# Variances block by block, masks awaited by piece, and an earlier normalisation in a four-layer graph kernel

## The chip, the cores and the metric

One core of a Trainium2 chip runs the whole program. The metric is device microseconds for one execution; the lower the better. Several timed runs of a kernel are compared by their median.

## The reference, cut to what matters

A graph of 3125 nodes (256 features) and 50000 edges goes through four residual layers, each followed by a layer norm:

```python
x = _layernorm(x + L0(x))     # three graph convolutions
x = _layernorm(x + L1(x))     # one attention:  c = leaky(q[src] + k[dst]); softmax over the edges of dst
x = _layernorm(x + L2(x))     # aggregation, then an MLP 256-1024-1024-256 with norms
x = _layernorm(x + L3(x))     # two attentions with relu
# _layernorm: m = mean, v = var over the 256 features; (x - m) / sqrt(v + 1e-5)
# an attention needs h = x @ W, q = h @ wq, k = h @ wk and, per dst, the greatest q over its sources
```

## The kernel before, in words

The 3125 nodes are NB = 25 blocks of P = 125 rows; five blocks make a group (GB = 5, NG = 5). The graph is held as two dense matrices in DRAM, edge counts (`a_dram`) and open or closed masks (`m_dram`), each 25 blocks of 125 x 3125. The node features `k.xs` stay in SBUF for the whole program. The stages run one after another, and a barrier of all engines stands between them:

- `stage_aggregate` "gcn": three passes of matmuls with the count matrix. The last pass adds to `k.xs` and takes `bn_stats` of each block.
- `stage_project` "p1" and `stage_attention` "t1": the first attention (`finish="res"`).
- `stage_aggregate` "gi": the aggregation of layer 2. Its prelude, class `Split`, first normalises all 25 blocks of `k.xs` on VectorE, then splits each group into a high and a low half (ScalarE makes `copy` and a scaled copy, VectorE one subtraction on 1280 columns), and TensorE's opening takes the first three rings of the matrix, column group by column group, as the groups come. Before it VectorE adds the identity to each ring buffer (`loops`), which needs that buffer's load.
- `stage_mlp`: 25 blocks, a pipeline written out by hand; `out(b)` closes a block on VectorE.
- `stage_project` "p3", `stage_attention` "t3" (`finish="relu"`), and "p4", "t4" (`finish="both"`, with the output).

A projection stage has a norm part (not in p4, whose source is `k.y`): VectorE aggregates 25 statistics with `bn_aggr`, adds epsilon, ScalarE takes roots, VectorE inverts. Then blocks go in steps. In step s VectorE makes the input `xin` of block s (L746 or L1229), TensorE transposes it and, one step later, multiplies it with the weights; two steps later VectorE reads `qk` of the block (L1234), and in p1 also writes `h` (L1237; in p3 and p4 ScalarE copies h). Five steps later, in step c + 5, VectorE takes the maximum of the block's mask plus q into `mx.qmax` (L1250, 625 columns). The first five steps are written out, a hardware loop runs the next twenty, five more are written out. Ahead of the loop VectorE waits until all five pieces of the masks (SyncE issues them first in the stage, five pieces of 781 KB, then five of the counts) are there, because a wait in the loop can't name a piece.

An attention goes over five groups of destinations. In a group ScalarE makes two exponentials per source block c and VectorE their maximum (pairwise, two blocks in an instruction) and the product with the counts, and TensorE multiplies it with `h` (ten instructions per block). In all groups but the last VectorE also takes the maxima of the next group. In t4's last group, which has none, `variances(0)` after block 7, `roots(0)` after 10, `factors(0)` after 11 and `normalise` from block 12 on (two blocks of `k.xs` after each of ten source blocks, on ScalarE) do the layer norm of 20 of the 25 blocks; that is done only there, since only there `out` is given.

Of the kernel before, what the change touches and what calls it, by code (L numbers as in the profile page):

```python
# [17 lines left out]
ALU = mybir.AluOpType  # L18
# [4 lines left out]
P = 125  # L23
# [7 lines left out]
GB = 5  # L31
# [721 lines left out]

class Split:
# [9 lines left out]
    def act(self, act, k, parts):  # L764

        act.wait_ge(self.s_ready, 1)
        root = k.rstd if self.normalise else k.dinv
        act.activation(root[:], root[:] if self.normalise else k.deg1[:], ACT.Sqrt).then_inc(self.s_root, 1)
        for n, out in enumerate(groups_of(parts)):
            act.wait_ge(self.s_given, n + 1)  # L770
            if not self.normalise:
                act.mul(out[:, :, 0:D], self.scratch[n % 2], 1.0 / LO).then_inc(self.s_hi, 1)
                continue
            x = groups_of(k.xs)[n]
# [5 lines left out]
    def dve_first(self, dve, k):  # L780

        if self.normalise:
            for b in range(NB):
                dve.bn_aggr(k.mv[:, b, :], k.stats[:, b, :])
            dve.drain()
            dve.tensor_scalar(k.rstd[:], k.mv[:, :, 1], LN_EPS, None, ALU.add).then_inc(self.s_ready, 1)
            dve.tensor_copy(k.mean[:], k.mv[:, :, 0])
            dve.wait_ge(self.s_root, 1)
            dve.reciprocal(k.rstd[:], k.rstd[:])
        else:  # L790
            dve.tensor_scalar(k.deg1[:], k.deg[:], 1.0, None, ALU.add).then_inc(self.s_ready, 1)
            dve.wait_ge(self.s_root, 1)
            dve.reciprocal(k.dinv[:], k.dinv[:])
            dve.drain()
            dve.tensor_scalar(k.dinv_lo[:], k.dinv[:], LO, None, ALU.mult)
        dve.drain()

    def dve_group(self, dve, k, parts, n):

        if n < NG:  # L800
            if self.normalise:
                for b in range(n * GB, (n + 1) * GB):
                    norm_block(dve, k, blk(k.xs, b), b)
                dve.drain().then_inc(self.s_given, 1)
            else:
                scale = k.dinv_lo[:, n * GB:(n + 1) * GB].unsqueeze(2).to_broadcast([P, GB, D])
                if n >= 2:
                    dve.wait_ge(self.s_lo, (n - 1) * GB)
                dve.tensor_tensor(self.scratch[n % 2], groups_of(k.xs)[n], scale, ALU.mult).then_inc(self.s_given, 1)
# [9 lines left out]
def stage_aggregate(nc, k, name, ring, passes, at_once, ahead, owns, mw=None, then=()):  # L819
# [8 lines left out]
    with ExitStack() as ctx:  # L828
# [32 lines left out]
        with nc.Block() as block:  # L861
# [150 lines left out]
            def _(dve):  # L1012
# [23 lines left out]
                def step(n, s, i):  # L1036
# [18 lines left out]
                    if s >= 2:  # L1055
# [26 lines left out]
                        else:  # L1082
# [3 lines left out]
                            dve.drain()  # L1086

# [51 lines left out]
def stage_project(nc, k, name, mx, source, norm, pw):  # L1139


    with ExitStack() as ctx:
# [14 lines left out]
        with nc.Block() as block:  # L1157
# [56 lines left out]
            def _(dve):  # L1214
                dve.memset(mx.qmax[:], -BIG)
                dve.drain().then_inc(mx.s_max, 1)
# [5 lines left out]
                def step(s, i, it=None):  # L1222
                    if at(s, 0):
                        if not isinstance(s, int) or s >= GB:
# [13 lines left out]
                    if at(s, GB):  # L1238
                        c = s - GB
                        if isinstance(s, int):  # L1240
                            dve.wait_ge(mx.s_mask[c // GB], 16)
                            mask = mx.masks[0:P, c // GB, :, i * P:(i + 1) * P]
                            q = qk[:, c, 0:1]
                        else:
                            mask = mx.masks[0:P, bass.ds(it - 1, 1), :, i * P:(i + 1) * P].rearrange(
                                "p a j n -> p (a j) n")
                            q = qk[:, bass.ds(c, 1), 0]
# [832 lines left out]
```

## Time and profile before

| what | value |
|---|---|
| median of 3 runs | 3155.88 us (3152.77 to 3159.24) |
| the profiled execution | 3155.71 us |
| its span, first to last instruction | 3154.2 us |
| TensorE matmul busy | 89% of the span |
| VectorE busy | 76% |
| ScalarE busy | 48% |
| projections p1, p3, p4 | about 52, 50 and 51 us |
| last group of t1, from about block 5 on | 46 us |
| mean granted TensorE clock | 0.957 of 2.4 GHz |

The span is what the trace covers; the execution's own time is 1.5 us more. Shares are averages over stages with different limits: a stage's own rows say what bounds it.

### The profile page before, as it was taken

What the parts mean: (1) busy time and instruction counts of PE and PEld (TensorE: products, weight loads), DVE (VectorE), ACT (ScalarE), POOL (GpSimd) and SP (SyncE); (2) the same over time, 40 slices, a digit from 0 to 9 for tenths busy, and PEclk for the clock granted to TensorE, in tenths of its full rate; (3) what the DMA queues carried; (4) which work ended last, traced back from release to release, by engine and by line L of the source; (5) the groups of instructions that cost most, each with busy time, mean ns of one, the idle gap of its engine ahead of it and who ended that gap; (6) DMA issues with size and microseconds to landing.
All of it is one profiled execution on the core that took longest, in us unless ns stands there. A gap on an engine that the chain in (4) does not pass through costs nothing. (4 is left out here: it accounts for less than half of the span.)

```text
span 3154.2 us, 53653 instructions
## 1 busy us (share of the span) xinstructions
PE 2799.9 (89%) x14076; PEld 1912.7 (61%) x14077; DVE 2400.3 (76%) x5669; ACT 1510.0 (48%) x2967; POOL 121.6 (4%) x180
## 2 busy tenths in 40 slices
PE   4999999995999999599897979999977999878887
PEld 2444444442666666487784646766755777657775
DVE  5888999995556555799977757777758888588886
ACT  1555566663111111455553236666645556455556
POOL 0000111111000000000000010000000000000001
PEclk9999999997999999799998989999988999989999
DMA  2233334444433332534205521000023332333321
GB/s 70 54 93 93 115 115 133 133 145 155 138 112 122 132 123 81 163 114 127 85 21 187 182 51 20 0 0 0 0 96 110 122 123 62 105 106 117 122 62 41
DMA packets 190297, 302.15 MB, mean 96 GB/s; under 512 B 30857, under 2 KB 166432, under 8 KB 190182
## 3 DMA queue, kind: packets, MB, share of 16 engines
q1 hardware_dynamic: 175814, 249.40, 25.7%
q0 software_dynamic: 14368, 51.37, 4.5%
q8 instruction: 54, 0.88, 0.1%
q14 instruction: 61, 0.50, 0.0%
HBM read 252.71 MB, written 47.98 MB: 95 GB/s over the span
## 5 line engine op out<-in xcount | busy, mean ns | idle before, releaser
L1576 PE MATMUL ps<-h_att,t_p 125*125 125x257 f32 x3750 | 865.0, 389 | 95.4 <-DVE t_p L1523 64.8
L1576 PEld LDWEIGHTS ps<-h_att,t_p 125*125 125x125 f32 x3750 | 704.4, 191 | 248.2 <-DVE t_p L1523 107.7
L1402 ACT ACTIVATE t_e<-t_rrow,q 125x625 f32<-125x625 f32 x375 | 303.5, 809 | 277.7 <-DVE t_p L1523 274.7
L1512 DVE TENSOR_TENSOR t_e<-t_e 125x1250 f32<-125x1250 f32 (+1 forms) x195 | 274.0, 1405 | 70.1 <-ACT t_e L1404 68.3
L1523 DVE SCALAR_TENSOR_TENSOR t_p<-t_e,m_counts 125x625 f32<-125x625 f32 x375 | 298.8, 805 | 28.1 <-PE ps L1576 16.7
L912 PE MATMUL ps<-parts_a,a_ring 125*125 125x512 f16 x1250 | 283.5, 384 | 33.6 <-DVE a_ring L1023 31.9
L1404 ACT ACTIVATE t_e<-t_rrow,q_slope 125x625 f32<-125x625 f32 x375 | 300.3, 801 | 0.0
L549 PE MATMUL ps<-marks,low_hot 125*128 125x504 f16 x1524 | 283.6, 316 | 7.1 <-DVE marks L425 6.8
L425 DVE TENSOR_SCALAR marks<-t_iota,begin,key 125x1050 f16<-125x1050 uint16 x508 | 279.4, 550 | 0.0
L556 PE MATMUL ps<-r_e,dst_hot 125*42 125x257 f32 x1016 | 273.0, 391 | 0.0
L1437 DVE SCALAR_TENSOR_TENSOR m_qmax<-m_masks,q,m_qmax 125x625 f32<-125x625 bf16 x288 | 249.5, 866 | 3.6
L912 PEld LDWEIGHTS ps<-parts_a,a_ring 125*125 125x125 f16 x1250 | 171.2, 138 | 130.1 <-DVE parts_a L815 31.6
L549 PEld LDWEIGHTS ps<-marks,low_hot 125*128 125x128 f16 x1524 | 116.5, 98 | 184.7 <-DVE marks L425 97.6
L469 ACT ACTIVATE f_hilo<-ea 128x250 f16 x255 | 105.3, 413 | 252.7 <-PE ps L531 161.7
L489 ACT ACTIVATE r_e<-ps 125x512 f32 x254 | 151.9, 598 | 53.0 <-PE ps L556 53.0
L530 PE MATMUL ps<-w_hi_e,f_hilo 128*125 128x256 f16 x510 | 136.7, 293 | 42.8 <-DVE f_hilo L402 36.4
L1724 PE MATMUL ps<-mw_hi,m_ut_hi 128*125 128x512 f16 x400 | 154.6, 387 | 11.0 <-ACT m_ut_hi L1804 10.8
L556 PEld LDWEIGHTS ps<-r_e,dst_hot 125*42 125x42 f32 x1016 | 100.4, 118 | 95.7 <-issue 46.4
L1804 ACT ACTIVATE m_ut<-ps,mw_cols 128x125 f32<-128x125 f32 x400 | 145.5, 498 | 21.1 <-PE ps L1715 21.1
L912 PE MATMUL ps<-parts_c,a_ring 125*125 125x512 f16 x625 | 141.4, 384 | 13.5 <-DVE a_ring L1023 13.5
L1724 PE MATMUL ps<-mw_lo,m_ut_hi 128*125 128x512 f16 x400 | 153.1, 383 | 0.0
L402 DVE SCALAR_TENSOR_TENSOR f_hilo<-ea,f_hilo 64x250 f16<-64x250 f16 x255 | 106.5, 418 | 55.3 <-ACT f_hilo L469 47.5
(290 smaller groups left out, 4161.4 us busy)
## 6 DMA issues: line engine op xcount, KB each, us to landing
a_ring<-a_dram SPq DMA_DIRECT2D x100, 781.2 KB, 4.4
m_masks<-m_dram SPq DMA_DIRECT2D x75, 781.2 KB, 6.0
m_counts<-a_dram SPq DMA_DIRECT2D x75, 781.2 KB, 4.6
ea<-in_eaT SPq DMA_DIRECT2D x255, 125.0 KB, 2.1
a_dram<-a_out POOLq DMA_DIRECT2D x25, 781.2 KB, 4.0
m_dram<-m_out POOLq DMA_DIRECT2D x25, 781.2 KB, 4.1
gi_staged<-in_L_gnn_w SPq DMA_DIRECT2D x10, 512.0 KB, 5.8
xs<-in_x POOLq DMA_DIRECT2D x1, 3125.0 KB, 35.5
```

The lines of the kernel that those rows point to most:

```text
L425: dve.tensor_scalar(marks[:, i], k.t_iota[:].rearrange("p c w -> p (c w)"), begin, key[:, tile[i]], ALU.add, ALU.is_equal).then_inc(s_mark ...
L489: act.activation(r[:, :, 0:D], mlp(t), ACT.Relu).then_inc(s_r, 1)
L549: mm = pe.matmul(k.ps[:, 3 * h + m, 0:(end - c) * W], low_hot[:, i, :], marks[:, i, c * W:end * W], start=(first and i == 0 and m < 2), st ...
L556: mm = pe.matmul(esum(h), dst_hot[:, i, :], r[:, i, :], start=False, stop=False, skip_group_check=True)
L912: mm = pe.matmul(k.ps[0:P, bank_of(i), :], a_ring[0:P, i, c * P:(c + 1) * P], parts[:, c, :], start=(c == 0), stop=(c == NB - 1), skip_gro ...
L1402: act.activation(e[:, m, 0, c % 2, :], rrow[:, 0].rearrange("p j n -> p (j n)"), ACT.Exp, bias=k.q[:, c:c + 1])
L1404: act.activation(e[:, m, 1, c % 2, :], rrow[:, 1].rearrange("p j n -> p (j n)"), ACT.Exp, bias=k.q_slope[:, c:c + 1]).then_inc(s_e, 1)
L1437: dve.scalar_tensor_tensor(qmax[:], chunk(masks, c), k.q[:, c:c + 1], qmax[:], ALU.add, ALU.max).then_inc(s_max, 1)
L1512: dve.tensor_tensor(x, x, e[:, m, 1, 0:many, :], ALU.max).then_inc(s_x, 1)
L1523: dve.scalar_tensor_tensor(p[:, p_slot(g, c)], e[:, m, 0, c % 2, :].rearrange("p (j n) -> p j n", j=GB), 1.0, chunk(counts, c), ALU.min, A ...
L1576: mm = pe.matmul(k.ps[0:P, j, 0:D + 1], p[:, p_slot(g, c), j, :], k.h[:, c, :], start=(c == 0), stop=(c == NB - 1))
L1724: pe.matmul(ps_m[1][:, n, :], ut_hi[:, 0, c, :], part_w[:, c, n * 512:(n + 1) * 512], start=(c == 0 and part_w is w2_hi), stop=False, skip ...
```

## The change

Four edits. (1) `bn_aggr` of each block moves from the head of p1 and p3 to the place where the block's statistics are made: in the last graph convolution pass, and in the MLP's `out(b)`, there through the small tiles `st3` and `mv` with a copy and two further drains. (2) In the projections the loop on VectorE is written out; the maximum of block c comes in step c + 3 instead of c + 5, it waits for the piece of the masks that it reads and no other, and the clearing of `qmax` moves from the head of the stage to behind step 2. (3) t1 now does in its last group what t4 does: variances, roots, factors and normalisation of 20 blocks. (4) The prelude of gi normalises only the last five blocks, ahead of the last group's split; its ScalarE takes their roots ahead of the third group.

```diff
 def norm_factors(dve, k, s_var, s_root):
-    for b in range(NB):
-        dve.bn_aggr(k.mv[:, b, :], k.stats[:, b, :])
-    dve.drain()
...
+LAST = slice(NB - GB, NB)
 class Split:
     def act(self, act, k, parts):
-        act.wait_ge(self.s_ready, 1)
-        root = k.rstd if self.normalise else k.dinv
-        act.activation(root[:], root[:] if self.normalise else k.deg1[:], ACT.Sqrt).then_inc(self.s_root, 1)
+        if not self.normalise:
+            act.wait_ge(self.s_ready, 1)
+            act.activation(k.dinv[:], k.deg1[:], ACT.Sqrt).then_inc(self.s_root, 1)
         for n, out in enumerate(groups_of(parts)):
-            act.wait_ge(self.s_given, n + 1)
...
+            if n == 2:
+                act.wait_ge(self.s_ready, 1)
+                act.activation(k.rstd[:, LAST], k.rstd[:, LAST], ACT.Sqrt).then_inc(self.s_root, 1)
+            if n == NG - 1:
+                act.wait_ge(self.s_given, 1)
...
     def dve_group(self, dve, k, parts, n):
...
+        if n == NG - 1 and self.normalise:
             dve.wait_ge(self.s_root, 1)
+            dve.reciprocal(k.rstd[:, LAST], k.rstd[:, LAST])
             dve.drain()
+            for b in range(NB)[LAST]:
+                dve.tensor_scalar(blk(k.xs, b), blk(k.xs, b), k.mv[:, b, 0:1], col(k.rstd, b), ALU.subtract, ALU.mult)
+            dve.drain().then_inc(self.s_given, 1)
...
# last pass of gcn, VectorE
                             dve.bn_stats(blk(k.stats, b), blk(k.xs, b))
                             dve.drain()
+                            dve.bn_aggr(blk(k.mv, b), blk(k.stats, b))
...
# projection, VectorE
-                dve.memset(mx.qmax[:], -BIG)
-                dve.drain().then_inc(mx.s_max, 1)
...
-                    if at(s, GB):
-                        c = s - GB
...
+                    if at(s, 3):
+                        c = s - 3
+                        dve.wait_ge(mx.s_mask[c // GB], 16)
...
-                for n in range(NG):
-                    dve.wait_ge(mx.s_mask[n], 16)
-                with dve.Fori(1, NG) as it:
-                    for i in range(GB):
-                        step(it * GB + i, i, it)
-                for i in range(GB):
-                    step(NB + i, i)
+                for s in range(NB + 3):
+                    step(s, s % GB)
+                    if s == 2:
+                        dve.memset(mx.qmax[:], -BIG)
+                        dve.drain().then_inc(mx.s_max, 1)
+                    if s == 3:
+                        dve.memset(k.h[:, :, D:D + 1], 1.0)
...
# attention
-        if out is not None:
+        early = out is not None or finish == "res"
+        if early:
             EARLY = NB - GB
...
-                        if 12 <= c < 22 and last and out is not None:
+                        if 12 <= c < 22 and last and early:
                             normalise(0, 2 * c - 24, 2 * c - 22)
...
# MLP, out(b), VectorE
-                    dve.bn_stats(blk(k.stats, b), blk(k.xs, b))
+                    dve.bn_stats(st3[:], blk(k.xs, b))
+                    dve.drain()
+                    dve.bn_aggr(mv[:, 2, :], st3[:])
+                    dve.drain()
+                    dve.tensor_copy(blk(k.mv, b), mv[:, 2, :])
                     dve.drain()
```

## Rows read from the trace of the kernel before

**Rows 1.** The page's head line.
```profile
span 3154.2 us, 53653 instructions
```

**Rows 2.** Timeline of p1: start us, us, engine, line, out<-in [idle before <-releaser].
```profile
1269.82 0.58 DVE L1215 MEMSET m_qmax<- 125x625 f32 x1 [1.52 <-PEq L62]
1270.52 1.76 DVE L736 BATCH_NORM_AGGREGATE mv<-stats 125x2 f32<-125x6 f32 x25
1272.37 0.18 DVE L738 TENSOR_SCALAR rstd<-mv 125x25 f32<-125x25 f32 x1
...
1273.54 1.06 DVE L746 TENSOR_SCALAR p_xin<-xs,mean,rstd 125x256 f32<-125x256 f32 x3
...
1277.33 0.16 DVE L1234 SCALAR_TENSOR_TENSOR p_qk<-ps,p_base 125x2 f32<-125x2 f32 x1 [2.73 <-PE ps L1208]
...
1279.34 0.16 DVE L1234 SCALAR_TENSOR_TENSOR p_qk<-ps,p_base 125x2 f32<-125x2 f32 x1 [1.20 <-PE ps L1208]
...
1283.43 0.41 DVE L746 TENSOR_SCALAR p_xin<-xs,mean,rstd 125x256 f32 x1 [2.46 <-DMA m_masks<-m_dram]
```

**Rows 3.** Timeline of p1, step 24 and the last four maxima.
```profile
1314.05 0.41 DVE L746 TENSOR_SCALAR p_xin<-xs,mean,rstd 125x256 f32 x1
...
1317.44 3.88 DVE L1250 SCALAR_TENSOR_TENSOR m_qmax<-m_masks,p_qk,m_qmax 125x625 f32<-125x625 bf16 x4
```

**Rows 4.** Timeline of p3: head, steps 5 and 24, last four maxima.
```profile
2343.50 0.58 DVE L1215 MEMSET m_qmax<- 125x625 f32 x1 [1.64 <-PEq L62]
...
2357.73 0.41 DVE L746 TENSOR_SCALAR p_xin<-xs,mean,rstd 125x256 f32 x1 [2.67 <-DMA m_masks<-m_dram]
...
2386.44 0.41 DVE L746 TENSOR_SCALAR p_xin<-xs,mean,rstd 125x256 f32 x1
...
2389.91 3.90 DVE L1250 SCALAR_TENSOR_TENSOR m_qmax<-m_masks,p_qk,m_qmax 125x625 f32<-125x625 bf16 x4
```

**Rows 5.** Timeline of p4: head, steps 5, 10 and 24, last four maxima.
```profile
2733.59 0.58 DVE L1215 MEMSET m_qmax<- 125x625 f32 x1 [1.01 <-PEq L1338]
...
2748.53 0.29 DVE L1229 TENSOR_SCALAR p_xin<-y 125x256 f32 x1 [7.16 <-DMA m_masks<-m_dram]
...
2757.42 0.28 DVE L1229 TENSOR_SCALAR p_xin<-y 125x256 f32 x1
...
2777.38 0.29 DVE L1229 TENSOR_SCALAR p_xin<-y 125x256 f32 x1
...
2780.25 3.90 DVE L1250 SCALAR_TENSOR_TENSOR m_qmax<-m_masks,p_qk,m_qmax 125x625 f32<-125x625 bf16 x4
```

**Rows 6.** Tile m_masks, 1266 to 1284 us: from issue to landing.
```profile
DMA to landing us min/median/max: 6.2/8.7/10.9
```

**Rows 7.** Timeline of t1's last group: product of block 7, denominators after the last matmul.
```profile
1615.04 0.79 DVE L1523 SCALAR_TENSOR_TENSOR t_p<-t_e,m_counts 125x625 f32<-125x625 f32 x1
...
1657.51 0.17 DVE L1463 TENSOR_SCALAR t_den<-ps 125x5 f32<-125x5 f32 x1 [7.86 <-PE ps L1576]
```

**Rows 8.** Timeline of t4's last group: the same two, and a table load between.
```profile
3092.37 0.79 DVE L1523 SCALAR_TENSOR_TENSOR t_p<-t_e,m_counts 125x625 f32<-125x625 f32 x1
...
3096.27 1.28 ACT L1402 ACT_TABLE_LOAD   x1
...
3138.04 0.17 DVE L1463 TENSOR_SCALAR t_den<-ps 125x5 f32<-125x5 f32 x1 [5.06 <-PE ps L1576]
```

**Rows 9.** Timeline of gi's opening: TensorE's first matmuls and the run behind them.
```profile
1671.01 1.51 PE L912 MATMUL ps<-parts_c,a_ring 125*125 125x512 f16 x3 [13.54 <-DVE a_ring L1023]
...
1671.46 23.28 PE L912 MATMUL ps<-parts_c,a_ring 125*125 125x512 f16 x99
```

**Rows 10.** Tile a_ring, issues 1662.1 and 1662.5 us: from issue to landing.
```profile
DMA to landing us min/median/max: 4.4/5.1/5.9
```

**Rows 11.** Waits, 1930 to 2340 us (the MLP): us in total, times, longest.
```profile
DVE m_ht_lo L1891 <- ACT m_ht_hi L1789: 30.2, 21, 1.5
```

**Rows 12.** Busy us of each engine (x), granted clock, DMA share, GB/s; p4 behind the wait.
```profile
2749.00:2750.00 1.00, 1.00 (x4) 0.91 (x5) 0.86 (x2) 0.41 (x2) 0.00 (x0) 0.50 1.05 350
```

More of the change, by code:

```diff
@@ L782, in dve_first @@
         if self.normalise:
-            for b in range(NB):
+            for b in range(NB)[LAST]:
                 dve.bn_aggr(k.mv[:, b, :], k.stats[:, b, :])
             dve.drain()
[L786 to L795, printed above, removed]
+            dve.tensor_scalar(k.rstd[:, LAST], k.mv[:, LAST, 1], LN_EPS, None, ALU.add).then_inc(self.s_ready, 1)
@@ L796, in dve_first @@
+            return
+        dve.tensor_scalar(k.deg1[:], k.deg[:], 1.0, None, ALU.add).then_inc(self.s_ready, 1)
+        dve.wait_ge(self.s_root, 1)
+        dve.reciprocal(k.dinv[:], k.dinv[:])
+        dve.drain()
+        dve.tensor_scalar(k.dinv_lo[:], k.dinv[:], LO, None, ALU.mult)
         dve.drain()
     def dve_group(self, dve, k, parts, n):
[L800 to L809, printed above, removed]
+        if n < NG and not self.normalise:
+            scale = k.dinv_lo[:, n * GB:(n + 1) * GB].unsqueeze(2).to_broadcast([P, GB, D])
+            if n >= 2:
+                dve.wait_ge(self.s_lo, (n - 1) * GB)
+            dve.tensor_tensor(self.scratch[n % 2], groups_of(k.xs)[n], scale, ALU.mult).then_inc(self.s_given, 1)
@@ L810, in dve_group @@
+        if n == NG - 1 and self.normalise:
+            dve.wait_ge(self.s_root, 1)
+            dve.reciprocal(k.rstd[:, LAST], k.rstd[:, LAST])
+            dve.drain()
+            for b in range(NB)[LAST]:
+                dve.tensor_scalar(blk(k.xs, b), blk(k.xs, b), k.mv[:, b, 0:1], col(k.rstd, b), ALU.subtract, ALU.mult)
+            dve.drain().then_inc(self.s_given, 1)
         if n >= 1:
@@ L1220, in _, with step @@
                     dve.drain().then_inc(s_shift, 1)
-                def step(s, i, it=None):
+                def step(s, i):
                     if at(s, 0):
-                        if not isinstance(s, int) or s >= GB:
+                        if s >= GB:
                             dve.wait_ge(s_tr, s - GB + 1)
@@ L1237, in step @@
                             dve.tensor_tensor(blk(k.h, b)[:, 0:D], y[:, 0:D], brow[:], ALU.add).then_inc(s_h, 1)
[L1238 to L1247 removed]
+                    if at(s, 3):
+                        c = s - 3
+                        dve.wait_ge(mx.s_mask[c // GB], 16)
                         dve.wait_ge(s_q, c + 1)
                         dve.wait_ge(mx.s_max, c + 1)
[L1250 removed]
+                        dve.scalar_tensor_tensor(mx.qmax[:], mx.masks[0:P, c // GB, :, c % GB * P:(c % GB + 1) * P],
+                                                 qk[:, c, 0:1], mx.qmax[:], ALU.add,
                                                  ALU.max).then_inc(mx.s_max, 1)
[L1253 to L1262 removed]
+                for s in range(NB + 3):
[5 more added lines that the diff above has]
+                        dve.memset(k.h[:, :, D:D + 1], 1.0)
                 dve.drain()
@@ L1307, in stage_attention @@
             s_var, s_root, s_shift, s_norm, s_store = (sem(v) for v in ("var", "root", "shift", "norm", "store"))
+        if out is not None:
             out_rows = out.rearrange("(b p) d -> p b d", p=P)
@@ L1407, in body @@
                             relus(g - 1)
-                        if c == 10 and last and out is not None:
+                        if c == 10 and last and early:
                             roots(0)
-                        if 12 <= c < 22 and last and out is not None:
+                        if 12 <= c < 22 and last and early:
                             normalise(0, 2 * c - 24, 2 * c - 22)
@@ L1526, in body @@
                             settle(g - 1, c - 2)
-                        if c == 7 and last and out is not None:
+                        if c == 7 and last and early:
                             variances(0)
-                        if c == 11 and last and out is not None:
+                        if c == 11 and last and early:
                             factors(0)
```

7 lines of the change are left out of this document (3 added, 4 removed).

## The prediction, made before the changed kernel ran

> **What bounds the kernel now.** I read the page first, for the span against which the sum is made [rows 1]. TensorE is busy for nine tenths of it, so an edit on VectorE pays only where TensorE waits. The timeline shows where that is: the three projections, where VectorE does most of the work of a step and TensorE waits for its next block, and the head of the aggregation of layer 2. The reader is to look in p1 at three places. At its head, 3.72 us pass from the first instruction of VectorE to the first block [rows 2]. Then VectorE idles: 2.73 and 1.20 us for the first two products, and 2.46 us for the masks, all five pieces of them [rows 2]. From then on a step takes (1314.05 - 1283.43) / 19 = 1.61 us, and four maxima at 0.97 us each stand alone at the end [rows 2, 3]. In p3 the step is (2386.44 - 2357.73) / 19 = 1.51 us [rows 4]. In p4 it is (2777.38 - 2757.42) / 14 = 1.43 us once it has settled, and 1.78 us over the five steps behind the wait of 7.16 us [rows 5], in which TensorE runs at half the clock, 1.2 GHz, having stood still in the wait [rows 12].
>
> **The projections.** Removed: clearing and aggregation ahead of the norm (2.55 us from the first instruction to the addition of epsilon), the wait for all pieces, two of the maxima that stand alone. The 25 maxima stay; three of them now fall into time in which VectorE idled or ran short steps. The clearing goes behind step 2, where VectorE would next wait 1.20 us for the second product; its 0.6 to 0.7 us are covered by that, and without this cover they would be the same 0.7 us as before.
>
> I rebuild each stage from its first instruction on VectorE.
>
> - p1: 1269.82, the norm chain 1273.54 - 1272.37 = 1.17, the first product 1277.33 - 1273.54 = 3.79 later, the second 2.01 behind that: 1276.8. Reading it and the first maximum (about 0.9 of 1.3 us) end at 1278.1, step 4 at 1279.7, where step 5 begins; before it began at 1283.43. Then 19 steps. In the written-out form the loop's address instructions are gone, but a product is also ready only some time after its block: I take 1.56, between the row's 1.61 and 1.52, an estimate of a bare step as four durations less their overlap (0.41 for the block, 0.16 for qk, about 0.4 for h, a maximum of at most 0.97, less some 0.4 that the engine overlaps). That gives 1309.3. Behind step 24 come the same 1317.44 - 1314.05 = 3.39 us and two maxima instead of four, 1.94: 1314.7. Before it ended at 1321.32. **Gain 6.6 us** (5.7 at 1.61; 7.4 at 1.52).
> - p3: 2343.50 + 1.17 + 3.79 + 2.01 = 2350.5; first maximum and step 4, without h, 2.5: 2353.0. 19 steps at 1.47: 2380.9. The end, 3.47 + 1.95, gives 2386.3 against 2393.81. **Gain 7.5** (6.7 at 1.51; 8.8 at 1.40) [rows 4].
> - p4: no norm. 2733.59 + 3.79 + 2.01 + 2.4 = 2741.8; 19 steps at 1.42: 2768.8; the end, 2.87 + 1.95: 2773.6 against 2784.15. **Gain 10.5** (8.6 if a few steps again run at half clock and the mean is 1.52; 12.4 at 1.32) [rows 5].
>
> Are the masks there? They land 6.2 to 10.9 us after issue, the later issued the later, some 2.2 us apart by the issues in 2 us and the spread [rows 6]; so the first piece should be there by about 5 us into the stage, and the first maximum comes after 7. Five blocks take 7 to 8 us, so the next pieces are early. Queued behind the waiting maximum is the next block, and TensorE waits for that; so a late piece would show at once. SyncE's reloads for the next group hang on the same count of maxima and only come earlier. The projections together: 24.6 us.
>
> **Aggregation where the statistics are made.** In the last pass of the convolutions one aggregate per block, well under 0.3 us, lies beside the matmuls of the next block; only the last shows: 0.2 us lost. In the MLP an aggregate, a copy and two drains are added. The norm chain above passes four small dependent instructions in 1.17 us, so two cost some 0.6; with all of it exposed, 25 blocks would cost 15 us. What hides it: behind `out(b)` VectorE waits 30.2 / 21 = 1.44 us for ScalarE's high half in every block that the view lists, the longest being 1.5 [rows 11]. So 0.6 becomes a shorter wait; nothing is late next. The last block has no cover: 0.5 lost. Bounds: 0 and, if a third of it leaked, 5.
>
> **t1's last group.** There, TensorE sets the pace and ScalarE has room, but not for all that is added: 20 normalisations, one root and two table loads. t4's last group is the same code with all of it. From block 7's product to the denominators it takes 3138.04 - 3092.37 = 45.67 us, t1's takes 1657.51 - 1615.04 = 42.47 [rows 7, 8]. t4 has an extra addition only in blocks before 7. **Loss 3.2 us**; bounds: 2.5, if t1's longer queue of finished products covers part, and 5. A table load is 1.28 us in the row [rows 8].
>
> The Trainium skill, "ScalarE: Activation LUTs", section "Table sets: the hidden batching unit", speaks against this edit: exponentials first, then roots, since each turn to the other set costs a load. By its figure, an estimate of 5.3 us for the two turns, the loss would be up to 2.8 us more than with two loads of the row's length. The comparison of the two groups holds whatever these turns really cost, so the sum doesn't need it.
>
> **gi's opening.** Before: all 25 blocks are normalised in it, and TensorE starts at 1671.0, 8.9 us behind the first ring load, and then runs on without a break [rows 9, 10]. After: ScalarE starts at once, two passes over a group (some 1.2 us each) and the split, 1.5, are done 4.2 us in. Now the ring is late: the first two buffers are issued at 1662.1 and 1662.5 and land 4.4 and 5.9 us later, at 1666.5 and 1668.4 [rows 10]. TensorE starts on the first at 1666.8, and on the second about 2.1 us later, as it still runs at half clock then. Each following group needs 15 matmuls, 3.3 to 3.5 us at the 23.28 / 99 = 0.235 us of the row, slow start included, and is ready sooner: the last, with its five normalisations (2 us), the root and a table load (1.5 us) on ScalarE, should be split by 1680, and TensorE comes to it at about 1682. So TensorE never waits, and **the gain is the earlier start, 4.2 us**, say 4.1; bounds 0 (a later buffer or the last group takes it back) and 5.
>
> **Sum.** 6.6 + 7.5 + 10.5 = 24.6; less 0.2, 0.5 and 3.2; plus 4.1: 24.8 us. The profiled execution took 3155.7 us, 1.5 more than its span, and stands 0.2 below the median of the runs shown: 3155.7 - 24.8 = 3130.9, and 3131 for the median, 0.8% less.
>
> **The rivals.**
>
> *The attention edits lose more than they bring.* The last group of t1 costs 5, the opening brings 0 as it waits for the ring's buffers: 24.6 - 0.7 - 5 = 18.9, 3137. For it: the ring's first buffers land one behind the other, 1.9 us apart, so the start can't be earlier than they are; against it: the first is there 4.5 us ahead of the old start. Chance 0.16.
>
> *The written-out steps are faster than I think*: bare steps of 1.52, 1.40 and 1.32 us give 28.6 in place of 24.6, 3127. Against it: a product is ready only so long after its block, and that chain runs through the same engines. Chance 0.12.
>
> *The pieces of the masks come together*, since five transfers share the queues: then VectorE waits at the first maximum until 1283.2, with 21 steps and the end still to go: 1283.2 + 0.9 + 20 x 1.56 + 5.3 is 1320.6, a gain of 0.7; of 1.5 in p3 and about 1.5 in p4. 4 us in all, 3152. Against it: landings that grow with the order of issue [rows 6]. Chance 0.05. It comes out as no change: 0.2%, 6.3 us, is what a measurement of this kernel can tell.
>
> *Slower: TensorE stays at half clock in the projections.* In p4 steps took 1.78 us on the mean behind the wait [rows 5, 12], and only part of them at half clock. If that held through 25 steps, each would cost at least 0.35 more; three stages 26 us, at about 1 us more a step 60 or so. From 0.33 us a step it takes the whole gain; at 0.7 the time is 3184. For it: TensorE idles in each step. Against it: TensorE idled in each step before too, and p4's steps settled at 1.43 us [rows 5]. Chance 0.03. Another 0.02 goes to a loss in the MLP or elsewhere that I don't see.
>
> **The numbers.** My forecast 0.62, the rivals as above. Predicted 3131; the range must reach the first and second rival: 3124 to 3141. Faster 0.91, same 0.05, slower 0.04.
>
> The Trainium skill, "Runtime: NRT & Kernel Launch", section "Instruction fetch mechanics", says that a taken branch can stall the fetch and that straight code is prefetched; by that the written-out steps would be the shorter ones, the second rival.
>
> **What the changed profile would show.** In p1 the first block 1.2 us after VectorE's first instruction; no wait for a mask DMA beyond a few tenths; 19 steps at 1.5 to 1.6; one to two maxima alone at the end; p4 without a second stretch at half clock. In the MLP the wait for the high half down from 1.44 to about 0.9, the block's period as it was. In t1's last group 45 to 46 us from block 7's product to the denominators. In gi TensorE's first matmul about 4.7 us into the stage and no wait for a split behind it. Wrong would be: a DMA wait at the first maximum, a longer block in the MLP, or TensorE waiting in the opening.

## The result, and the profile after

| | before | after |
|---|---|---|
| median of the timed runs | 3155.95 us (3152.77 to 3159.24) | 3130.03 us (3127.54 to 3131.41) |
| span of the profiled execution | 3154.2 us [rows 1] | 3129.9 us |

The ratio is 0.9917, with a 95% interval of 0.9902 to 0.9932: 0.8% faster, where 3131 was forecast. The total came out 1 us from the forecast, but that is partly luck: the projections brought 5.8 us more than forecast, and about as much was lost in gi's opening and in stretches that the forecast had put at nothing. So the reading goes by stage. Below, a stage of projections is measured from VectorE's first instruction to the end of the last maximum, and the first group of an attention from VectorE's computing of the slopes to its first denominators.

The timeline of p1 in the changed kernel, to be held against [rows 2, 3] (start, duration, engine and line, and in brackets the idle time before and what ended it):

```profile
1270.81 0.18 DVE L735 TENSOR_SCALAR rstd<-mv 125x25 f32<-125x25 f32 x1 [1.30 <-PEq L62]
...
1271.99 1.06 DVE L743 TENSOR_SCALAR p_xin<-xs,mean,rstd 125x256 f32<-125x256 f32 x3
1275.78 0.16 DVE L1237 SCALAR_TENSOR_TENSOR p_qk<-ps,p_base 125x2 f32<-125x2 f32 x1 [2.73 <-PE ps L1213]
1275.85 0.41 DVE L1240 TENSOR_TENSOR h_att<-ps,p_bias 125x256 f32<-125x256 f32 x1
1276.35 0.58 DVE L1253 MEMSET m_qmax<- 125x625 f32 x1
1277.06 0.41 DVE L743 TENSOR_SCALAR p_xin<-xs,mean,rstd 125x256 f32<-125x256 f32 x1
1277.38 0.16 DVE L1237 SCALAR_TENSOR_TENSOR p_qk<-ps,p_base 125x2 f32<-125x2 f32 x1
...
1277.79 0.86 DVE L1246 SCALAR_TENSOR_TENSOR m_qmax<-m_masks,p_qk,m_qmax 125x625 f32<-125x625 bf16 x1
...
1280.08 0.40 DVE L743 TENSOR_SCALAR p_xin<-xs,mean,rstd 125x256 f32<-125x256 f32 x1
1280.40 0.15 DVE L1237 SCALAR_TENSOR_TENSOR p_qk<-ps,p_base 125x2 f32<-125x2 f32 x1
1280.47 0.41 DVE L1240 TENSOR_TENSOR h_att<-ps,p_bias 125x256 f32<-125x256 f32 x1
1280.80 0.85 DVE L1246 SCALAR_TENSOR_TENSOR m_qmax<-m_masks,p_qk,m_qmax 125x625 f32<-125x625 bf16 x1
1281.58 0.40 DVE L743 TENSOR_SCALAR p_xin<-xs,mean,rstd 125x256 f32<-125x256 f32 x1
...
1308.59 0.40 DVE L743 TENSOR_SCALAR p_xin<-xs,mean,rstd 125x256 f32<-125x256 f32 x1
...
1311.97 1.87 DVE L1246 SCALAR_TENSOR_TENSOR m_qmax<-m_masks,p_qk,m_qmax 125x625 f32<-125x625 bf16 x2
```

The reader is to see three things. The first is that the first block comes 1.18 us after the first instruction. The second is that the clearing (0.58 at 1276.35) stands where VectorE waited for the second product, and no row carries a wait for `m_masks` any more: the first maximum starts at 1277.79, 7.0 us into the stage. The third is the step: from step 5 to step 24 it takes (1308.59 - 1280.08) / 19 = 1.50 us, its four instructions follow each other without a gap (1280.08 to 1281.58), and two maxima stand alone at the end. The stage takes 1313.84 - 1270.81 = 43.0 us, where it took 51.5.

The same views of p3 and p4, to be held against [rows 4, 5]:

```profile
2338.54 0.18 DVE L735 TENSOR_SCALAR rstd<-mv 125x25 f32<-125x25 f32 x1 [1.50 <-PEq L62]
...
2347.52 0.41 DVE L743 TENSOR_SCALAR p_xin<-xs,mean,rstd 125x256 f32<-125x256 f32 x1
...
2374.48 0.41 DVE L743 TENSOR_SCALAR p_xin<-xs,mean,rstd 125x256 f32<-125x256 f32 x1
...
2377.95 1.88 DVE L1246 SCALAR_TENSOR_TENSOR m_qmax<-m_masks,p_qk,m_qmax 125x625 f32<-125x625 bf16 x2
...
2721.26 0.70 DVE L1232 TENSOR_SCALAR p_xin<-y 125x256 f32<-125x256 f32 x3 [0.85 <-PEq L1334]
...
2729.24 0.29 DVE L1232 TENSOR_SCALAR p_xin<-y 125x256 f32<-125x256 f32 x1
...
2754.21 0.29 DVE L1232 TENSOR_SCALAR p_xin<-y 125x256 f32<-125x256 f32 x1
...
2757.07 1.88 DVE L1246 SCALAR_TENSOR_TENSOR m_qmax<-m_masks,p_qk,m_qmax 125x625 f32<-125x625 bf16 x2
```

p3 has 1.42 us a step and takes 41.3 us (50.3 before), p4 1.31 us a step and 37.7 us (50.6 before). In p3, where ScalarE copies `h`, VectorE isn't full: from step 5 to step 24 it waits 13 times for the product, 2.4 us in all:

```profile
DVE p_qk L1237 <- PE ps L1213: 2.4, 13, 0.2
```

Busy time by window in p4 (the granted clock is the third number from the right) shows a clock of 1.00 behind step 5; the second stretch at half clock [rows 12] is gone:

```profile
2730.00:2740.00 10.00, 9.98 (x48) 6.33 (x46) 9.15 (x24) 5.14 (x16) 0.00 (x0) 1.00 1.07 363
```

t1's last group, gi's opening and the MLP, to be held against [rows 7, 9, 11]. VectorE's timeline of the group:

```profile
1608.05 0.79 DVE L1519 SCALAR_TENSOR_TENSOR t_p<-t_e,m_counts 125x625 f32<-125x625 f32 x1
...
1653.71 0.16 DVE L1459 TENSOR_SCALAR t_den<-ps 125x5 f32<-125x5 f32 x1 [5.06 <-PE ps L1572]
```

TensorE's timeline of gi, and two windows of it:

```profile
1663.15 8.13 PE L916 MATMUL ps<-parts_c,a_ring 125*125 125x512 f16 x23 [9.48 <-DVE a_ring L1027]
```

```profile
1667.00:1669.00 2.00, 2.00 (x6) 1.12 (x5) 2.00 (x2) 1.83 (x2) 0.00 (x0) 0.50 1.04 431
1669.00:1671.00 2.00, 2.00 (x10) 1.21 (x9) 1.92 (x6) 0.55 (x1) 0.00 (x0) 0.95 0.82 274
```

A window of gi in the kernel before, from TensorE's first matmul on:

```profile
1671.00:1674.90 3.90, 3.89 (x10) 2.09 (x11) 3.68 (x9) 2.51 (x3) 0.00 (x0) 0.50 0.87 338
```

One line of the waits in the MLP:

```profile
DVE m_ht_lo L1887 <- ACT m_ht_hi L1785: 20.2, 21, 1.0
```

From block 7's product to the denominators it now takes 45.66 us. TensorE starts in gi 9.4 us behind them, where it was 13.5, but it stays at half clock until about 1669.2, 6 us, where it was about 4 (1671.0 to 1675.0). The first value that VectorE makes of gi's sums (`gi_z`) comes 27.1 us behind the denominators, where it was 30.1; it is called gi's first value below. The wait for ScalarE's high half is 20.2 / 21 = 0.96 us a block.

The balance from the two profiled executions, in us (a plus is a gain):

| stretch | forecast | measured |
|---|---|---|
| p1, p3, p4 | 6.6 + 7.5 + 10.5 = 24.6 | 8.5 + 9.0 + 12.9 = 30.4 |
| aggregates in the convolutions; in the MLP | -0.2; -0.5 | -0.05; hidden in the blocks, -0.8 behind the last one |
| t1's last group | -3.2 | -3.2 from block 7 on (-2.8 for the whole group) |
| gi's opening | +4.1 | +3.0 to gi's first value, 2.6 to its end |
| first groups of t1, t3 and t4 | 0 | -0.9 -0.8 -0.9 |
| first 786 us -0.7, the MLP's start -0.6, t3's later groups -0.6, small ones | 0 | -2.3 |
| sum (the spans; the rows are rounded) | 24.8 | 24.3 |

### The profile page after: what moved, and what is told of

Its sections match the earlier page's. It is cut to its first block and busy times, and to the rows that moved or that the text cites. A ratio compares the mean times of both kernels' runs of the same rounds, so it can differ in the third digit from the quotient of the medians.

```text
span 3129.9 us, 53417 instructions
## 1 busy us (share of the span) xinstructions
PE 2804.8 (90%) x14076; PEld 1913.5 (61%) x14077; DVE 2396.1 (77%) x5676; ACT 1522.1 (49%) x2990; POOL 118.8 (4%) x180
## 5 line engine op out<-in xcount | busy, mean ns | idle before, releaser
L489 ACT ACTIVATE r_e<-ps 125x512 f32 x254 | 151.9, 598 | 53.3 <-PE ps L556 53.3
L1720 PE MATMUL ps<-mw_hi,m_ut_hi 128*125 128x512 f16 x400 | 154.6, 387 | 10.7 <-ACT m_ut_hi L1800 10.5
L556 PEld LDWEIGHTS ps<-r_e,dst_hot 125*42 125x42 f32 x1016 | 100.5, 118 | 95.8 <-issue 46.4
```

The costliest lines, as they stand in the source:

```text
L489: act.activation(r[:, :, 0:D], mlp(t), ACT.Relu).then_inc(s_r, 1)
L556: mm = pe.matmul(esum(h), dst_hot[:, i, :], r[:, i, :], start=False, stop=False, skip_group_check=True)
L1720: pe.matmul(ps_m[1][:, n, :], ut_hi[:, 0, c, :], part_w[:, c, n * 512:(n + 1) * 512], start=(c == 0 and part_w is w2_hi), stop=False, skip ...
```

## The experiments

Every kernel was timed beside the kernel before on its own chip. The first 786 us are the same code in all of them and took 783.0 to 787.3 us in the profiled executions; so a difference under some 3 us is read from the stages, not from the whole.

**Each edit by itself.** *Projections alone*: the kernel before with the diff of `stage_project`, the aggregates still in `norm_factors`.

> The kernel before with the projections of the change alone (written out, 3 blocks behind, each piece waited for on its own, clearing behind step 2); the aggregates stay ahead of the norm. Theory: the gain is in the steps. From VectorE's first instruction to the end of the maxima, p1 takes about 45 us in place of 51.5, p3 43 in place of 50.3 (each about 2 us above the full change, the aggregates), p4 38 in place of 50.6; together 26 us less, 3130 us for the kernel. Rival 1, a good part of what the three stages gained comes from the aggregates: then the gain is under 22 us, above 3134. Rival 2, the stages only gained because other edits moved the cores' clock or the masks: then p1, p3 and p4 stay within 3 us of the times before.

Measured: 3133.8 against 3158.6 us, ratio 0.9917 (0.9901 to 0.9934). p1 takes 45.4, p3 42.8, p4 37.3 us; in sum 26.9 us less than before. By the stages the theory holds and both rivals fall; the whole gained 24.8 us, 2 less than the stages.

*Aggregates alone*: `bn_aggr` moved to the convolutions and to `out(b)`, everything else as before.

> The kernel before with the aggregates alone moved to where the statistics are made (last pass of the convolutions, end of the MLP block); projections and attention as before; gi's opening still aggregates all 25 blocks. Theory: p1 and p3 begin their norm about 1.9 us earlier each, the MLP's wait of VectorE for the high half falls from 1.44 to about 0.96 us a block and its block stays at 18.06 us, the last block costs 0.5 to 0.8: some 3 us less in all, 3153 us. Rival: the aggregate with its copy and two drains is not hidden in the MLP: 25 blocks of 0.3 to 0.6 us cost 7 to 15 us, so 4 to 12 us more than before, 3160 or above. Second rival: it moves every later stage by the clock, then t1's first group is 0.9 us longer here too.

Measured: 3163.0 against 3158.6 us, ratio 1.0014 (1.0004 to 1.0023). It is slower, and neither theory had the reason. The MLP is as the theory said: the wait is 20.1 us in 21 blocks, from the first to the last block 433.1 us (433.2 before). But p1 takes 53.3 us in place of 51.5 and p3 52.3 in place of 50.3. Its timeline of p1:

```profile
1269.38 0.58 DVE L1213 MEMSET m_qmax<- 125x625 f32 x1 [1.46 <-PEq L62]
...
1283.11 0.41 DVE L743 TENSOR_SCALAR p_xin<-xs,mean,rstd 125x256 f32 x1 [5.17 <-DMA m_masks<-m_dram]
...
1284.63 0.41 DVE L743 TENSOR_SCALAR p_xin<-xs,mean,rstd 125x256 f32 x1
...
1287.38 0.41 DVE L743 TENSOR_SCALAR p_xin<-xs,mean,rstd 125x256 f32 x1
...
1289.52 0.41 DVE L743 TENSOR_SCALAR p_xin<-xs,mean,rstd 125x256 f32 x1
```

and two windows of it:

```profile
1279.00:1282.00 3.00, 0.00 (x0) 0.00 (x0) 0.00 (x0) 0.00 (x0) 0.00 (x0) 1.00 1.07 362
1283.00:1289.00 6.00, 5.43 (x16) 4.18 (x17) 4.34 (x12) 2.17 (x6) 0.00 (x0) 0.51 1.07 363
```

The masks' last piece ends the wait 13.7 us behind VectorE's first instruction, as before (1283.43 - 1269.82 = 13.6) [rows 2]. So the 2 us taken from the head, and more, went into the wait, which grew from 2.46 to 5.17 us. In the longer wait TensorE had nothing to do, its granted clock fell from 1.00 to 0.50, and steps 6 and 7 behind it took 2.75 and 2.14 us in place of about 1.6; behind the shorter wait of the kernel before it had stayed at 1.00. In these two stages, which wait for a transfer, work taken from ahead of the wait was worth nothing, or less. The second rival's sign is there too: t1's first group takes 76.4 us, 0.9 more than before; more on that at the end.

*Attention edits alone*: the diff of `stage_attention` and `Split`.

> The kernel before with the two attention edits alone: the last group of t1 normalises 20 blocks, gi's opening only the last five. Theory: from block 7's product to the denominators 45.7 us (42.5 before), gi's first value 3 us sooner than before from the denominators: between no change and 1 us slower, 3155 to 3157 us. Rival 1: the loss of t1's last group is smaller when p1 is the old one: then 2 us or more faster. Rival 2: TensorE's half clock at gi's opening takes the whole gain: 3 us slower.

Measured: 3160.16 against 3158.61 us, ratio 1.0003 (0.9993 to 1.0012): no change. The group from the fourth to the fifth denominators takes 59.42 us (56.16 before), gi's first value comes 26.6 us behind them (30.1 before). The theory holds and both rivals fall: a loss of 3.3 and a gain of 3.5.

**Together.** *The full change again*, for comparison on the same chip:

> The full change once more, beside the others of this group. Theory: on this chip too the three projections take 43, 41 and 38 us, the last group of t1 45.7 us; about 26 us faster than before. Rival: the 0.9 us by which the first group of each attention was longer belongs to the change; then t1, t3 and t4 again take 76.4, 81.7 and 81.3 us from the slopes to the first denominators. If it is only where TensorE's clock steps up, they scatter between 75.5 and 76.7, 80.7 and 81.7, 80.4 and 82.0, as they did in the kernels with one edit each.

Measured: 3129.6 against 3157.7 us, ratio 0.9914 (0.9897 to 0.9930); the stages are within 0.15 us of the first profile, and the first groups again take 76.4, 81.8 and 81.3 us. That is the rival's sign. It doesn't make the edits the cause, though: the kernel with five blocks behind, below, has all four edits, and its first group of t1 takes 75.5 us, as before the change.

*Projections and aggregates*, without the attention edits:

> The full change without the two attention edits: projections and aggregates. Theory: the aggregates alone lost 4.4 us, since the masks' last piece lands at the same time and the longer wait leaves TensorE at half clock; with the pieces waited for one by one the same edit brings the 1.8 us of each head: 3.4 us in p1 and p3 together less than with the projections alone, less 0.8 at the end of the MLP: 2 to 3 us faster than the projections alone, within 1 us of the full change. Rival 1: the aggregates cost something in the MLP or the convolutions that the stages' heads don't show; then this is no faster than the projections alone (3133.8 against 3158.6 before). Rival 2: the attention edits together bring or cost over 2 us, then this stands that far from the full change.

Measured: 3126.9 us, ratio 0.9903 (0.9887 to 0.9920). p1 takes 43.3 and p3 41.3 us, 2.1 and 1.5 less than with the projections alone: the aggregates that lose by themselves gain behind the other edit. It is also 2.7 us faster than the full change, which looks like the second rival. By the stages it isn't: t1's last group and gi's first value together stand 0.6 us *behind* the full change (55.8 + 30.9 against 59.0 + 27.1). Most of the difference lies in t3's first group, 79.7 us against 81.8. There TensorE's first transposes wait for the row of biases, which comes while a piece of the masks is reloaded, and VectorE for the transposes: 6.0 us here, 6.8 in the full change. That is 0.8 of the 2.1 us; for the other 1.3 the traces show only that TensorE spent 18.9 us of this group at half clock here and 25.5 in the full change. The wait for the biases was tried next.

**Inside the projections.** *All pieces at once*: the full change, with this behind step 4, written out as it is:

```diff
-                        dve.wait_ge(mx.s_mask[c // GB], 16)
+                        if c == 0:
+                            dve.wait_ge(mx.s_mask[0], 16)
...
+                    if s == GB - 1:
+                        for n in range(NG):
+                            dve.wait_ge(mx.s_mask[n], 16)
```

> The full change, but behind step 4 VectorE waits for all five pieces of the masks, as the kernel before did; the steps stay written out and the maxima 3 blocks behind. Theory: the pieces' last landing, 13 to 15 us behind VectorE's first instruction in each projection, is what the old form waited for, and waiting for one piece at a time is worth more than half of the gain. VectorE then waits 3 to 4 us in p1 and p3 and 6 to 7 in p4, and TensorE, standing still, falls to half clock and loses 1.4 us more in the steps behind: 15 to 19 us slower than the full change. Rival: the written-out steps with a short distance bring it all; then the wait is made up by shorter steps behind it, and this is less than 6 us slower.

Measured: 3146.4 us, ratio 0.9968 (0.9955 to 0.9980), 16.8 more than the full change. p1, p3 and p4 take 49.1, 46.4 and 43.8 us, 6.1, 5.0 and 6.1 more. The theory holds, the rival falls.

*The loop back*: as that one, with `dve.Fori(1, NG)` over steps 5 to 24.

> As the one that waits for all the pieces behind step 4, but steps 5 to 24 of VectorE are a hardware loop again (four rounds of five steps, masks and columns addressed by the round), 3 blocks behind. Theory: the loop's step is 1.61, 1.51 and 1.43 us in the three stages where the written-out one is 1.50, 1.42 and 1.30: 20 steps in each, 6.5 us more than the same kernel written out. Rival 1: the shorter step comes from the shorter distance of the maximum, not from the form: then within 1 us of the same kernel written out. Rival 2: loop starts cost a fetch each, then over 10 us more.

Measured: 3154.3 us, ratio 0.9987 (0.9978 to 0.9997), 8.0 more than the same kernel written out. The stages take 51.0, 48.8 and 47.1 us, 7.5 more in sum. The theory holds, both rivals fall. Timeline of p1, first written out (steps 5, 10 and 24), then with the loop (the same, and steps 12 and 13 between):

```profile
1284.46 0.41 DVE L743 TENSOR_SCALAR p_xin<-xs,mean,rstd 125x256 f32<-125x256 f32 x1 [4.20 <-DMA m_masks<-m_dram]
...
1293.80 0.40 DVE L743 TENSOR_SCALAR p_xin<-xs,mean,rstd 125x256 f32<-125x256 f32 x1
...
1314.81 0.40 DVE L743 TENSOR_SCALAR p_xin<-xs,mean,rstd 125x256 f32<-125x256 f32 x1
```

```profile
1285.62 0.41 DVE L743 TENSOR_SCALAR p_xin<-xs,mean,rstd 125x256 f32 x1 [4.18 <-DMA m_masks<-m_dram]
...
1295.32 0.40 DVE L743 TENSOR_SCALAR p_xin<-xs,mean,rstd 125x256 f32 x1
...
1298.53 0.41 DVE L743 TENSOR_SCALAR p_xin<-xs,mean,rstd 125x256 f32 x1
1298.95 0.16 DVE L1237 SCALAR_TENSOR_TENSOR p_qk<-ps,p_base 125x2 f32 x1
...
1300.20 0.41 DVE L743 TENSOR_SCALAR p_xin<-xs,mean,rstd 125x256 f32 x1
1300.52 0.15 DVE L1237 SCALAR_TENSOR_TENSOR p_qk<-ps,p_base 125x2 f32 x1
...
1317.59 0.41 DVE L743 TENSOR_SCALAR p_xin<-xs,mean,rstd 125x256 f32 x1
```

Over the last 14 steps it is (1314.81 - 1293.80) / 14 = 1.50 us written out and (1317.59 - 1295.32) / 14 = 1.59 in the loop, with the same four instructions in each; in p3 1.40 and 1.51, in p4 1.28 and 1.42. So the gain in the projections, 30.2 us against the full change of this group, is 17.2 for waiting by the piece, 7.5 for the written-out form, and 5.5 for the rest (the shorter heads, the clearing, the distance). The shares hold for this order of taking the edits away; the form was not measured with the wait by the piece, which the loop can't have. The Trainium skill, "Runtime: NRT & Kernel Launch", section "Instruction fetch mechanics", says that a taken branch can stall the fetch and that unrolling avoids it. The direction agrees with the 0.09 to 0.14 us a step here, but the trace puts most of it elsewhere. A round has five steps and a branch at its end. In p1, from step 10 on, every other step is long, 1.63 to 1.71 us, and the others take 1.50 to 1.55, whether a branch is near or not. In a long one VectorE's second instruction starts 0.42 us behind the first (step 12 above) and not 0.32 (step 13). Every step of the loop holds five or more register instructions of 0.04 to 0.10 us, ahead of and between its four instructions on data, and the written-out steps hold none. The nine of these steps that neither hold a branch nor follow one take 1.57 us on the mean, against 1.50 written out.

*Five blocks behind*: the full change with `at(s, 5)`, `c = s - 5` and `range(NB + 5)`.

> The full change with the maxima five blocks behind instead of three, still written out. Theory: the 25 maxima cost VectorE the same wherever they stand; two more stand alone at the end of each stage, and two less lie in the stage. In p1 and p3 the steps without a maximum are short, so most of it comes back: the stages are 1 to 2 us longer each, 3 to 5 us in all, 3133 to 3135 us, with the step's period as in the full change (1.50, 1.42, 1.30 us). Rival 1: the written-out form brings everything and the distance nothing: within 1 us of the full change. Rival 2: with three behind, the maximum waits for its own block's data; then with five behind the step gets shorter by some 0.05 us or more, and the stage is no longer than with three.

Measured: 3131.7 against 3158.6 us, ratio 0.9912 (0.9896 to 0.9929). The stages take 44.6, 43.3 and 38.4 us, 4.1 more in sum than with three; the last 14 steps of p1 have the same 1.50 us. By the stages the theory holds and both rivals fall. The whole came out below the 3133 to 3135 us expected, and its ratio can't be told from that of the full change: the first groups of the attentions were 0.9, 1.1 and 0.5 us shorter here.

**What the turn of the tables costs.** *Root only*: t1's last group without its 20 normalisations, which this kernel leaves out altogether.

> The full change, but in t1's last group only the root of the 20 variances is made; the 20 normalisations are left out, so gi takes 20 blocks that are not normalised. Theory: root and table loads, 2.8 us, lie in ScalarE's slack of 12.0: the group takes 56.0 to 56.3 us, as before the change. Rival: the turn of the tables stops the exponentials at a bad moment and costs most of the 3.2 us: 58 us or more.

Measured: the group takes 55.78 us, as without the edit (55.79 in the kernel with projections and aggregates). The theory holds, the rival falls. The whole, one execution, is 3123.3 us. Groups of ScalarE's instructions in t1's last group in the changed kernel (count, then busy us, mean ns, idle us before them):

```profile
L1380 ACT ACTIVATE xs<-xs,t_shift,rstd 125x256 f32<-125x256 f32 x20 | 10.8, 585 | 2.2 <-DVE t_shift L1498 2.2
L1374 ACT ACT_TABLE_LOAD x1 | 1.3, 1283 | 0.0
```

What ScalarE waits for in that group: first in the changed kernel,

```profile
ACT t_e L1398 <- DVE t_p L1519: 4.9, 4, 2.8
```

then in the kernel before, and with the root only:

```profile
ACT t_e L1402 <- DVE t_p L1523: 11.9, 10, 3.2
```

```profile
ACT t_e L1398 <- DVE t_p L1519: 8.7, 9, 2.8
```

ScalarE waited 11.9 us for VectorE before. Root and loads take 2.8 (from 1610.42 to 1613.24) and leave 8.7: they are hidden. The normalisations, 10.8 us with 2.2 of waiting for the factors, are what no longer fits, and they make the 3.2 us.

**Versions that go further.** *Biases later*: the full change, with the wait at its first reader.

```diff
-                if bias is not None:
-                    dve.wait_ge(s_w, 16)
                 dve.drain().then_inc(s_set, 1)
...
                 def take(g):
                     dve.wait_ge(s_pv, g * NB + NB)
+                    if bias is not None and isinstance(g, int) and g == 0:
+                        dve.wait_ge(s_w, 16)
```

> The full change, and in t3 and t4 the wait for the row of biases is moved from the head of the stage, where TensorE's first transpose hangs on it, to the first place that reads it, 60 us later. Theory: VectorE's wait for the first transposes falls from 6.7 us to the 1.7 of t1, which has no biases: 5 us less in each of t3 and t4, their first groups near 76.5 us and 76.3; 9 to 10 us faster than the full change, 3120 us. Rival 1: the masks, reloaded in the same stretch, are as late as the biases; then the wait moves to the first maxima of the next group and the gain is under 3 us. Rival 2: TensorE starts earlier into half clock and the scatter of the clock takes part of it: 5 to 8 us.

Measured: 3117.4 against 3157.1 us, ratio 0.9878 (0.9861 to 0.9894). VectorE's wait for the first transposes of t3, in the full change and here:

```profile
2386.20 0.68 DVE L1443 TENSOR_REDUCE t_top<-ps 125x4 f32<-125x500 f32 x1 [6.82 <-PE ps L1554]
```

```profile
2378.41 0.68 DVE L1441 TENSOR_REDUCE t_top<-ps 125x4 f32<-125x500 f32 x1 [1.69 <-PE ps L1554]
```

The first groups fall from 81.8 to 75.8 us in t3 and from 81.3 to 75.4 in t4: 11.8 us, more than the 9 to 10 expected. The wait itself is 5.1 us shorter in t3 and 5.6 in t4 (6.67 to 1.08); the other 1.1 us are gained behind it. The full change was timed on another chip, so this goes by the stages; the two ratios, 0.9878 and 0.9914, agree with it. Both rivals fall.

*Half the normalisations*: that, and in t1's last group `normalise(0, c - 12, c - 11)` for 10 blocks; gi takes the roots of the other 15 ahead of its second group and normalises each group of five ahead of its split.

> As the one with the wait for the biases moved, and t1's last group normalises only 10 blocks, one beside each of the blocks 12 to 21; gi's opening normalises the other 15, each group of five ahead of its split. Theory: ScalarE had 12.0 us of slack in that group before the change; the full change adds 10.8 us of normalisations, 2.8 of root and table loads and a wait of 2.2, 15.8 in all, and the group gets 3.2 us longer. With half the normalisations it is 10.4, inside the slack: the group takes 56 to 56.6 us again in place of 59.0, gi's first value still comes 27 to 27.6 us behind the denominators: 2 to 3 us faster than with the biases alone. Rival 1: what costs is the root with its two table loads; then the group stays at 58 or above. Rival 2: gi's opening needs its blocks sooner than VectorE delivers them: then gi gives back 2 us or more.

Measured: 3116.4 us, ratio 0.9871 (0.9855 to 0.9887). The group takes 56.55 us, and gi's first value comes at 28.5, later than expected: TensorE now waits 1.4 us for a split. By the stages that is 1.0 us less in sum than with the biases alone, where 2 to 3 were expected; the whole times can't tell them apart. The first rival falls, and the second came in part: gi gave back 1.5 us.

*Biases later, no attention edits*:

> Projections, aggregates and the moved wait for the biases, without the two attention edits. Theory: the 2.7 us by which projections and aggregates alone beat the full change were 2.1 us of t3's first group, where the biases landed earlier, and not the attention edits: from t1's last group to gi's first value the two differ by 0.6 us in the full change's favour. With the biases out of the way this is 0 to 1 us slower than the full change with them moved. Rival: the attention edits cost 2 to 3 us by themselves; then this is 2 to 3 us faster.

Measured: 3117.1 us, ratio 0.9878 (0.9862 to 0.9894); group and gi 55.8 + 30.8 = 86.6 us, where the kernel with the biases later has 59.0 + 27.0 = 86.0. The theory holds by the stages: the attention edits are worth 0.6 us there. The whole times can't tell the two kernels apart (3117.1 and 3117.4), and the rival's 2 to 3 us fall.

## Why the prediction was right in sum, and where it was wrong

- **The heads and the masks: right.** Nothing waits for a piece, the clearing is covered, the first maximum comes at 7.0 us, as forecast. Step 5 begins 0.6, 0.5 and 0.2 us sooner than reckoned in p1, p3 and p4, which is some 1.4 of the 5.8 us by which the projections beat the forecast.
- **The step of the projections: mis-sized, 4.1 us of the 5.8.** The forecast took 1.56, 1.47 and 1.42 us and set 1.52, 1.40 and 1.32 aside as a rival of 0.12; it is 1.50, 1.42 and 1.31. That rival's case for the projections is what happened: 30.4 us, where it gave 28.6 and the forecast 24.6. In p1 the argument that a product is ready only some time after its block failed: the steps have no idle time at all, VectorE is the bound with four instructions that start 0.32, 0.07, 0.33 and 0.78 us apart. The estimate of the bare step from their durations (1.52) was right there, and the forecast moved away from it towards the old row. In p3 the argument held in part: VectorE has three instructions and waits for the product in 13 of 19 steps, 2.4 us in all, 0.13 a step. The loop experiment shows that the old row held 0.09 to 0.14 us that belong to the form.
- **The aggregates at the head, counted as 2.55 us with the clearing: right only beside the other edit.** The forecast rebuilt the stage as a whole, which is why it held; my later expectation for the edit alone added the terms and had the wrong sign (4.4 us more in place of 3 less).
- **The MLP's cover: right.** 1.44 became 0.96 and the block kept its 18.06 us. The last block cost 0.8, not 0.5.
- **t1's last group: right**, 45.66 us where 45.67 was read from t4's group. The cause is the one assumed, ScalarE's room. The forecast priced all that is added together; that only the normalisations cost, the experiment showed. The Trainium skill, "ScalarE: Activation LUTs", section "Table sets: the hidden batching unit", says that exponentials and roots should be batched apart, and puts two turns at about 5.3 us; the trace has 2.8 for both loads with the root between them, and all of it lay in slack, so the edit loses by its normalisations and not by mixing sets. (By the page's figure the two turns would cost 5.3 - 2 x 1.28 = 2.7 us more than the rows' loads, not 2.8 as the prediction has it.)
- **gi's opening: mis-sized**, 3.0 us and 2.6 at its end in place of 4.1. TensorE does start 4.8 us into the stage and is not made to wait by a split. But the forecast priced the earlier start at its full length. TensorE runs at half clock for 6 us from its start, where it was about 4 before, and so does less in the time gained. Half a clock for 2 us more is the missing 1 us. Two other kernels start TensorE as early and bear this out: with the attention edits alone it ran 5.0 us at half clock and gi's first value came 3.5 us sooner than before, with all pieces at once 3.3 us and 4.1 us sooner. The clock at the start of each:

```profile
1672.50:1677.40 4.90, 4.90 (x12) 2.64 (x13) 1.45 (x3) 4.89 (x5) 0.00 (x0) 0.50 1.02 424
```

```profile
1669.40:1672.70 3.30, 3.27 (x8) 1.84 (x9) 0.23 (x1) 3.29 (x4) 0.00 (x0) 0.50 1.02 419
```

- **The rest, forecast at nothing: 5 us lost.** The first group of each attention took 0.8 to 0.9 us more. In t3 0.7 of it is the later landing of the biases. For the others the kernels with other edits give 75.5 to 76.7 us in t1 and, with the wait for the biases where it was, 80.4 to 82.0 in t4, with no order by edit. The granted clock explains a part: the two kernels at 75.5 us in t1, the one before and the one with five blocks behind, spent 14.8 us of the group at half clock, the full change and the aggregates alone 19.9; but the one at 76.7 spent 17.1. No edit was shown to cause it. The first 786 us, 0.7 longer, are not touched by the change. What sets these is left open.

The rival of the lossy attention edits (5 lost, 0 gained) didn't come: by the stages they are worth 0.2 to 0.3 us alone and 0.6 beside the others. The masks didn't land together: in the changed kernel's p1 the last four pieces landed at 1277.6, 1279.7, 1282.0 and 1284.2, some 2.2 us apart as reckoned. TensorE didn't stay at half clock in the projections.

## What to carry to other kernels

When one wait for several transfers is split by the piece, each reader waiting for its own, do that first: here it was more than half of the gain, and it decides whether work taken from ahead of the wait is worth anything. Rebuild a stage from its rows with all edits in it; the terms of single edits don't add across a wait. If the estimate of a bare step says that one engine is full, as in p1, believe it over a row that still holds the cost of the old form. And look at the head of every stage for a wait that stands ahead of its first reader, as the row of biases did: two lines gave 12 us, half as much as the whole change.

## What the runs showed of the hardware

- A standstill can cost more than its length: in the kernel with the aggregates alone TensorE was idle for some 5 us, its granted clock fell to 0.50 and two of the next three steps took 4.9 us in place of 3.2.
- A root between exponentials on ScalarE, with a table load of 1.28 us on each side, took 2.82 us in all, and with room on ScalarE they cost the kernel nothing.
- A 125 KB row of biases issued together with 781 KB of masks held TensorE's first transposes, and VectorE behind them, back 5.1 us longer in t3 than where nothing waited for it, and its landing varied by 0.8 us between kernels whose code there is the same.
- A hardware loop of VectorE cost 0.09 to 0.14 us a step of 1.3 to 1.5 us over the same instructions written out. In p1 most of it wasn't tied to the branch: every other step was the long one, and every step held register instructions.
- Half clock cost about half its length: with TensorE starting gi equally early, 6.0, 5.0 and 3.3 us at a granted clock of 0.50 went with 3.0, 3.5 and 4.1 us gained to gi's first value.
